# A quantised transformer block: the second layer norm's statistics and a bias addition moved to earlier steps

**Trace summary.** One profiled execution on the slowest core, in us unless ns is written; L12 is line 12 of the kernel. 1 busy time (PEld: TensorE's weight loads), 2 busy tenths in 40 slices (PEclk: granted clock), 3 DMA queues, 4 the chain that ended last, 5 costly groups with the idle time before them and its releaser, 6 DMA issues.

```text
span 2895.9 us, 65784 instructions
## 1 busy us (share of the span) xinstructions
PE 2588.4 (89%) x16476; PEld 1926.7 (67%) x16476; DVE 2195.9 (76%) x4384; ACT 2200.2 (76%) x8062; POOL 2262.5 (78%) x4582
## 2 busy tenths in 40 slices
PE   5679999999999999999999999999999999999888
PEld 4446666666666666766666666666666667676666
DVE  4777778787777888777878777778777777877752
ACT  3577788777788877788887778787778887787752
POOL 3697878887788887788888877888888888788841
PEclk8679999999999999999999999999999999999999
DMA  4243333333333333333333333333333333333311
GB/s 114 55 77 73 72 77 73 74 74 80 72 71 75 72 74 81 74 70 80 70 75 74 78 69 77 70 73 74 83 75 70 81 69 71 77 73 73 66 34 30
DMA packets 617875, 209.88 MB, mean 72 GB/s; under 512 B 548304, under 2 KB 617296, under 8 KB 617296
## 3 DMA queue, kind: packets, MB, share of 16 engines
q1 hardware_dynamic: 612272, 206.65, 33.4%
q10 hardware_dynamic: 5280, 0.41, 0.2%
HBM read 55.99 MB, written 16.78 MB: 25 GB/s over the span
## 4 chain that ended last, share of the span: by engine, by line
POOL 28%; PE 27%; ACT 19%; issue 15%; DVE 9%; DMA 2%; DVEq 0%; ACTq 0%; POOLq 0%; SPq 0%
POOL pn L997 25%; PE L L452 15%; ACT ex L618 12%; PE L L473 6%; PE L L444 3%; DVE total L804 2%; ACT L618 2%; POOL rstd L1011 2%; DMA pt<-pn 2%; ACT hq_hi L633 2%; PE S L533 1%; PE O L549 1%; DVE hq_lo L842 1%; ACT gelu L646 1%; DVE bn L913 1%
## 5 line engine op out<-in xcount | busy, mean ns | idle before, releaser
L997 POOL TENSOR_SCALAR pn<-ex,inv_total,inv_delta 128x128 uint8<-128x128 f32 x4096 | 1871.7, 475 | 480.4 <-DVE inv_total L812 464.1
L618 ACT ACTIVATE ex<-S,shift 128x128 f32<-128x128 f32 x4096 | 1304.1, 388 | 284.9 <-POOL pn L997 250.4
L780 DVE TENSOR_REDUCE negmax<-S 128x8 f32<-128x1024 f32 x512 | 620.8, 1213 | 220.3 <-PE S L533 220.2
L618 ACT ACTIVATION_READ_ACCUMULATOR ex<-S,shift 128x1 f32 x2432 | 565.8, 233 | 45.9 <-issue 45.9
L473 PE MATMUL L<-w,y 128*128 128x256 f32 x2048 | 474.7, 386 | 3.4 <-DVE xb L887 1.7
L452 PE MATMUL L<-hf_hi,w_hi 128*128 128x512 f32 x1024 | 439.5, 429 | 9.5 <-ACT gelu L646 4.6
L473 PEld LDWEIGHTS L<-w,y 128*128 128x128 f32 x2048 | 390.1, 194 | 57.1 <-DVE xb L887 3.1
L452 PE MATMUL L<-hf_lo,w_hi 128*128 128x512 f32 x1024 | 405.7, 396 | 0.0
L452 PE MATMUL L<-hf_hi,w_lo 128*128 128x512 f32 x1024 | 404.7, 395 | 0.0
L804 DVE TENSOR_REDUCE total<-ex 128x4 f32<-128x512 f32 (+1 forms) x352 | 272.6, 774 | 74.7 <-ACT ex L618 72.7
L549 PE MATMUL O<-pt,vp 128*32 128x128 f16 x4096 | 214.7, 225 | 98.2 <-DMA pt<-pn 94.2
(11 more groups left out here) (106 smaller groups left out, 4133.2 us busy)
## 6 DMA issues: line engine op xcount, KB each, us to landing
xin<-in_x SPq DMA_DIRECT2D x32, 512.0 KB, 3.7
xr<-in_x SPq DMA_DIRECT2D x32, 512.0 KB, 3.7
xin<-in_ctx SPq DMA_DIRECT2D x32, 512.0 KB, 3.7
out<-xb SPq DMA_DIRECT2D x64, 256.0 KB, 2.2
pt<-pn SPq DMA_TRANSPOSE x512, 3.0
y<-in_ff_w SPq DMA_DIRECT2D x2, 1024.0 KB, 6.0
w<-in_ff_w SPq DMA_DIRECT2D x1, 1024.0 KB, 10.1
ex<-in_a_wq SPq DMA_DIRECT2D x1, 256.0 KB, 3.8
```

Of the source, the lines that this page charges most:

```text
L618: last = act.activation(ex[:, r, h * P:(h + 1) * P], S[:, 2 * r + q, (h % 4) * P:(h % 4 + 1) * P], ACT.Exp, bias=shift[:, r, h:h + 1], sca ...
L780: dve.tensor_reduce(negmax[:, r, :], heads(S[:, 2 * r:2 * r + 2, :].rearrange("p a n -> p (a n)")), AX.X, ALU.max, negate=True).then_inc(m ...
L997: last = pool.tensor_scalar(low[:, h, :, 0], ex[:, r, h * P:(h + 1) * P], inv_total[:, r, h:h + 1], inv_delta[:, 4 * att + 3:4 * att + 4], ...
```

**Starting point.**

| what | value |
|---|---|
| median time | 2898.58 us (2897.62 to 2902.98) |
| profiled execution, own time | 2897.67 us |
| its span | 2895.9 us |
| busy PE / DVE / ACT / POOL | 89% / 76% / 76% / 78% |
| one pass in the middle (1387.1 to 1472.5 us, from one addition to `xr` to the next) | 85.4 us |
| in 85.4 us of the middle (1385.40 to 1470.80): busy PE, DVE, ACT, POOL | 78.75, 67.79, 68.83, 70.57 us |
| chain that ended last: POOL, PE, ACT, issue, DVE | 28%, 27%, 19%, 15%, 9% |

**Task.**

```python
h1 = _ln(x, ln1_g, ln1_b)
x = _attn(h1, h1, a1_wq, a1_wk, a1_wv, a1_wo, a1_bo, d_q1, d_k1, d_v1, d_w1) + x
h2 = _ln(x, ln2_g, ln2_b)
x = _attn(h2, context, a2_wq, a2_wk, a2_wv, a2_wo, a2_bo, d_q2, d_k2, d_v2, d_w2) + x
h3 = _ln(x, ln3_g, ln3_b)
hg = h3 @ ff_w1 + ff_b1
a, g = jnp.split(hg, 2, axis=-1)
x = a * jax.nn.gelu(g, approximate=False) @ ff_w2 + ff_b2 + x
```

**Change tried.** The statistics of the second layer norm move on VectorE from the list of step 0 to that of step 15 of the pass before. As VectorE serves these lists one step late, they now run at the start of step 0, ahead of that step's residual additions, and no longer at the start of step 1. Its chain on GpSimd moves from step 1 to step 0. The bias addition to `xr` on GpSimd moves from step 15, behind that step's normalisation, to step 14, ahead of it, and the transfer of `xr` on the sync engine's queue from step 13 to step 12.

```diff
-                    if t == 13 and it.has(1):
+                    if t == 12 and it.has(1):
...
                         sp.dma_start(xr[:, :, :], of_group(x_v, i + 1)).then_inc(xr_in, 16)
...
             def layer_norms(it, t):
                 i = it.i
-                if t == 0 and it.has(-1):
-                    wait_all_before(dve, it)
-                    ln_stats(it, 1, xa, i - 1)
+                if t == 15 and it.has(0):
+                    for s in {it.bank("wo1", s): s for s in range(GS)}.values():
+                        wait_emptied(dve, it, "wo1", s)
+                        dve.sem_inc(dve_waited, 1)
+                    ln_stats(it, 1, xa, i)
...
                 for t in range(STEPS):
                     b1, t1 = it.back(t - 1)
+                    if t == 14 and it.has(1):
+                        pool.wait_ge(xr_in, (i + 2) * 16)
+                        with_bias(xr, xr, 0).then_inc(xb1_done, 1)
                     if b1.has_duo(t1):
                         normalise(b1, t1)
-                    if t == 1 and it.has(-1):
+                    if t == 0 and it.has(-1):
                         ln_rstd(it, 1, i - 1)
...
-                    if t == 15 and it.has(1):
-                        pool.wait_ge(xr_in, (i + 2) * 16)
-                        with_bias(xr, xr, 0).then_inc(xb1_done, 1)
```

**After the run.** The edit cost 3.4% of the run time.

| what | before | after |
|---|---|---|
| median time | 2898.17 us | 2995.07 us |
| its runs | 2897.62 to 2902.98 us | 2984.82 to 3016.78 us |
| ratio to before, 95% interval | | 1.034 [1.0282, 1.0399] |
| profiled execution, own time and span | 2897.67 and 2895.9 us | 3016.78 and 3015.0 us |

The change makes the kernel 3.4% slower, about 97 us, or 3.1 us in each of some 31 full passes; 2863 us was forecast.

The account below looks back on a forecast made before the run. GpSimd was taken to bound the second half of each pass; 2.05 us gained less about 0.7 us lost gives 1.3 us per pass, some 40 us over 31 passes, taken as 35 us: 2863 us, range 2835 to 2902 us.

Parts of the forecast that it names:

- GpSimd bounds the stretch, and the chain of 2.05 us on it should go into an idle piece: GpSimd, second half of each pass: moving the layer norm's chain behind step 15's normalisation, before a wait, gains 2.05 us.
- The addition to `xr` delays the normalisation of step 13 by about 0.7 us: GpSimd: the 2.35 us addition moves to where GpSimd waited 1.67 us, so the later normalisation slips about 0.7 us.
- Moving that addition frees VectorE of 1.9 us of a held cast: VectorE: two casts took 2.51 us beside GpSimd's addition, 0.64 us elsewhere; some 1.9 us of stall should vanish.
- The statistics ahead of the additions leave step 0's sums about 0.3 us late: VectorE: statistics (1.41 and 0.38 us) before step 15's residual additions, with the stall gone, make the first step's sums 0.3 us late.
- The way to slower, the stall stays and the statistics cost 0.7 us a pass, 2920 us: VectorE: the cast's stall has another cause; statistics' 1.8 us delay transposes and sums, net 0.7 us per pass; slower 0.13.
- the 1.3 us forecast: Net gain per pass: 2.05 us gained, about 0.7 us lost to the later step 13 and the statistics.

**Why the prediction was wrong.**

The main cause of the 97 us is that VectorE's residual addition of step 15 comes 2.5 us later behind the casts ahead of it. Before, 3.10 us lay from the start of the last casts of a pass to that addition; after, 5.60 us (1355.43 - 1349.83). TensorE, which needs the PSUM bank that the addition empties, waited 36.1 us for it in 13 passes of the middle (1000 to 2200 us), 2.8 us each, against 2.6 us in 14 passes together before. Two things make it late together: VectorE's wait at the end of the loop's body, where its branch back stands, on average 3.0 us (38.9 us in 13 passes), and the 1.85 us of statistics placed right behind it. With VectorE's loop written out, so that it makes no branch, and the whole change in place, the addition came 2.26 us behind the casts' start and the kernel took 2875.01 us, 0.8% less than before. With the loop kept and only the statistics put behind the addition, the loss fell from 3.4% to 1.4% (2947.79 us, against 2906.71 us of the kernel before on the same chip), so their place ahead of it is more than half of the loss.

Step by step:

- **GpSimd bounds the stretch, and the chain of 2.05 us on it should go into an idle piece.** This holds in the main, though GpSimd's normalisations also waited for sums in that stretch, 1.67 and 1.14 us in one pass of before. With the whole change in place and VectorE's loop written out, the chain runs straight behind step 15's normalisation, and TensorE's wait for the transposed probabilities falls from 29.3 us in 14 passes to 3.3 us. In the changed kernel itself the chain does not lie in idle time, as GpSimd first waits 2.15 us for its statistics.
- **The addition to `xr` delays the normalisation of step 13 by about 0.7 us.** With only that addition and its transfer moved it came 0.71 us later, and the kernel took 2919.91 us, 23 us or 0.75 us a pass over 31 passes more than before. TensorE's wait for the residual addition grew in it from 2.6 to 12.3 us in 14 passes.
- **Moving that addition frees VectorE of 1.9 us of a held cast.** This is the step that failed. The cast was indeed held by GpSimd's addition (the pair takes 2.64 us also without a branch, and 0.50 us when the addition is elsewhere). The Trainium skill (SBUF — State Buffer, "Who interferes with whom") has a Vector cast in its two-port mode and a GpSimd instruction exclude each other for a whole instruction. The trace agrees as to the exclusion: without a branch the casts began at 1387.62 us, 0.06 us behind GpSimd's addition, and ended at 1390.26 us, 0.35 us behind its end; no row shows the mode. But the stall was no cost of its own: the wait at the loop's end passed under it, with 0.58 us left to see. With the addition moved alone, a wait of 2.81 us stood there instead. Writing out VectorE's loop in the kernel before gained nothing: 2897.30 us, ratio 0.9999.
- **The statistics ahead of the additions leave step 0's sums about 0.3 us late.** With no stall to gain, their price was whole. That they delay the transposes of the context was foreseen, but nothing was booked for it, and TensorE waited 2.8 us a pass there. With the statistics and chain moved alone, the kernel took 2997.50 us. Nor do the terms add up: 1.79 us of statistics against 1.9 us of stall would have left the sums 0.1 us early, and 0.3 us late beside the 0.7 us of step 13 makes 1.0 us lost, where 0.7 us was booked. The row that should have warned me was already in the trace of before: VectorE's 0.58 us idle, marked "issue", just ahead of the addition, at the loop's end.
- **The way to slower, the stall stays and the statistics cost 0.7 us a pass, 2920 us.** It had the right place, but too small a size: 0.7 us a pass against 3.1 measured. A late addition also delays the feed-forward product, on which VectorE then waits with the next row maximum behind it (2.3 us a pass in place of 0.04), and TensorE's clock falls. Five filler products in the wait, which kept the clock at 1.00, brought the time to 2978.15 us, so the clock is about a fifth of the loss.

With the statistics behind the additions 1.4% of loss was still left; there they delay the row maximum instead. No run splits the branch itself from the rest: writing the loop out takes away the branch and the register arithmetic of its waits together. Without the branch the change gains 0.7 us a pass, about half of the 1.3 us forecast, while other waits of TensorE grew (for exponentials, from 27.1 to 41.9 us in the same stretch).

**What to carry to other kernels.**

A stall may be the cover of another wait that ends at nearly the same time; before booking its removal as a gain, look at what the engine has to do next, and at a loop's end reckon with its branch. In a loop that each engine runs in program order, work put right behind the branch is put on the path of whatever the first instruction behind it releases: compare passes that are written out with those of the loop, as the trace of one run holds both. And one can write out the loop of a single engine to see what its loop's end costs.

**What the runs showed of the hardware.**

VectorE's wait at the end of the loop's body was on average 3.0 us in the changed kernel (38.9 us in 13 passes) and 2.8 us with only the addition to `xr` moved (39.3 us in 14). Behind a cast that was held for 2.5 us, 0.72 us were left on average in the kernel before (10.1 us in 14 passes) and 0.95 us with only the statistics moved (12.3 us in 13). The passes without a branch have no such wait. The Trainium skill (Runtime: NRT & Kernel Launch, "Instruction fetch mechanics") says that a taken branch out of the range already fetched makes the engine fetch its instructions by DMA before it goes on. The DMA totals agree with it: the instruction queue moved 302 packets in the changed kernel and 211 with VectorE's loop written out, 301 and 210 in the kernel before. No row ties a packet to the wait: in the 6 us around the end of a pass the queue moved 4 packets with VectorE's branch and 4 without it.

TensorE's clock fell from 2.4 to 1.2 GHz after waits of 2.6 to 3.0 us in some passes and not in others: after 2.63 us of waiting the same product took 4.82 us in one pass and 3.72 us in the next. With only the statistics moved it took 4.57 us after a wait of 2.16 us. The spread of the changed kernel's runs, 2985 to 3017 us, goes with their mean clock, 0.969 to 0.960.
